# Graph network on one core: chunks padded to single tiles, so that a pair of tiles may straddle two chunks

### What does this kernel compute?

```python
h = relu(layernorm(x))
# layer 0: edge weights from a hyperbolic distance, weighted mean of neighbours
h0 = mobius_matvec(weight, h)
dist = sqdist(h0[src], h0[dst])
edge_e = exp(-leaky_relu(logmap0(1 / (1 + dist))))
out = segment_sum(edge_e * logmap0(h0)[dst], src) / segment_sum(edge_e, src)
x = x + proj(expmap0(elu(out)))
# layer 1: two linear maps with batch norm over all edges, sum, two over all nodes
h = relu(layernorm(x))
e = concat([h[src], h[dst], edge_attr])
m = bn_relu(e @ Wm1 + bm1)
m = bn_relu(m @ Wm2 + bm2)
u = concat([h, segment_sum(m, src)])
x = x + bn_relu(bn_relu(u @ Wu1 + bu1) @ Wu2 + bu2)
```

### What was edited?

Chunks are padded to whole single tiles, which makes 208 blocks. Tiles are still handled in pairs, and the second tile of a pair can now belong to the next chunk. A second half of the table holds, for each pair, 0 or 1: how much the second tile's chunk is above the first's. In the gather stages the second tile's table address is (chunk + step) times the width. In the summing stages the first product of a pair writes a region of two chunk widths (message columns, then columns of zeros), the second writes one width at a PSUM address worked out from the step, and one addition of two widths goes to the accumulator. The accumulators are one chunk longer. The loops leave the last four blocks outside instead of the last two.

```diff
-NPAIRS = (E + NCH * (2 * P - 1 + 7)) // (2 * P) + 1
-NBLK = -(-2 * NPAIRS // TB)
+NTILES = (E + NCH * (P - 1 + 7)) // P + 1
+NBLK = -(-NTILES // TB)
 NBLK += NBLK % 2
...
+Q4 = (NBLK - 1) // 4
+TAIL = NBLK - 4 * Q4
...
+        def steps_of(eng, t):
+
+            _, c = nc.values_load_multi_w_load_instructions(
+                ids[0:1, ds(t + HCOL * P, TB // 2)], engines=[eng.engine], min_val=0, max_val=1,
...
+            return c
...
                 def step(g, i, k, last=False, end=False):
                     consume(t, ot_rdy)
-                    chunks = chunks_of(t, k * (TB // 2))
+                    chunks, steps = chunks_of(t, k * (TB // 2)), steps_of(t, k * (TB // 2))
...
                             m = t.matmul(XS[h][:, n, 0:3 * D + 3], OT3[g % 2][:, o, :],
-                                         T0[:, ds(chunks[o // 2] * TW, 3 * D + 3)], start=True, stop=True)
+                                         T0x[:, ds((chunks[o // 2] + steps[o // 2]) * TW if o % 2 else chunks[o // 2] * TW, 3 * D + 3)], start=True, stop=True)
...
-                o = (q.AG2 if n % 2 else AG)[:, ds(chunks[n] * width, width)]
-                c0 = base + n // (TB // 4) * 512 + n % (TB // 4) * stride
-                v.tensor_tensor(o, o, ps[:, c0:c0 + width], ALU.add).then_inc(q.add, 1)
+                o = (q.AG2X if n % 2 else AGX)[:, ds(chunks[n] * width, 2 * width)]
+                c0 = base + pair_at(n, width)
+                v.tensor_tensor(o, o, ps[:, c0:c0 + 2 * width], ALU.add).then_inc(q.add, 1)
...
+        def pair_at(n, width):
+
+            each, half = 512 // (2 * width), TB // 4
+            bank = n // half * -(-half // each) + n % half // each
+            return bank * 512 + n % half % each * (2 * width)
+
+        def add_up(t, onehots, msg_at, pitch, zero_at, width, base, steps):
+
+            for n in range(TB):
+                o, m_at = base + pair_at(n // 2, width), msg_at + n * pitch
+                hot = onehots[:, n * P:(n + 1) * P]
+                if n % 2 == 0:
+                    step = zero_at - m_at
+                    pair = big[:, m_at:m_at + 2 * step].rearrange("p (k s) -> p k s", k=2)[:, :, 0:width]
+                    m = t.matmul(ps[:, o:o + 2 * width].rearrange("p (k s) -> p k s", k=2), hot, pair, start=True, stop=False)
+                else:
+                    m = t.matmul(ps[:, ds(steps[n // 2] * width + o, width)], hot, big[:, m_at:m_at + width], start=False, stop=True)
+                yield n, m
...
                     hold(t, "t", oh4[g], i * 3 + 3)
                     hold(t, "t", u0.freed[b], i * 2 + (1 + g // 2))
-                    for n in range(TB):
-                        o = b * 2048 + n // 2 * P
-
-                        m = t.matmul(ps[:, o:o + P], O4[g][:, n * P:(n + 1) * P],
-                                     G0[g][:, n * ROW:n * ROW + P], start=(n % 2 == 0), stop=(n % 2 == 1))
+                    steps = steps_of(t, (i * 4 + g) * (TB // 2))
+                    for n, m in add_up(t, O4[g], g0_at[g], ROW, g0_at[g] + TB * ROW, AGW, b * 2048, steps):
...
                 def sums(b, i):
+                    steps = steps_of(t, (i * 2 + b) * (TB // 2))
                     hold(t, "t", u1_msg[b], i + 1)
                     hold(t, "t", u1.oh[b], i * 2 + 2)
                     hold(t, "t", u1.freed[b], i + 1)
-                    for n in range(TB):
-                        o = AGS[b] + n // (TB // 2) * 512 + n // 2 % (TB // 4) * D
-                        m = t.matmul(ps[:, o:o + D], u1.O[b][:, n * P:(n + 1) * P],
-                                     MSG[b][:, n * D:(n + 1) * D], start=(n % 2 == 0), stop=(n % 2 == 1))
+                    for n, m in add_up(t, u1.O[b], msg_at[b], D, none_at, D, AGS[b], steps):
```

More of the change, by code:

```diff
@@ L35 @@
 SLOTS = NT * P
-NPR = NT // 2
-TCOL = -(-NPR // P)
+Q4 = (NBLK - 1) // 4
+TAIL = NBLK - 4 * Q4
+TCOL = -(-NT // P)
+TCOL += TCOL % 2
+HCOL = TCOL // 2
 ROW = 68
@@ L84, in build @@
         X = sb("X", [P, NCH, D])
-        HA = sb("HA", [P, NC * (D + AGW)])
+        HA = sb("HA", [P, NC * (D + AGW) + AGW])
         HB = HA[:, 0:NC * D]
         AG = HA[:, NC * D:NC * (D + AGW)]
+        AGX = HA[:, NC * D:NC * (D + AGW) + AGW]
         ids = sb("ids", [1, TCOL * P], I32)
@@ L140, in chunks_of @@
             _, c = nc.values_load_multi_w_load_instructions(
-                ids[0:1, ds(t, 8)], engines=[eng.engine], min_val=0, max_val=NC - 1,
+                ids[0:1, ds(t, TB // 2)], engines=[eng.engine], min_val=0, max_val=NC - 1,
                 skip_runtime_bounds_check_because="ids is clamped to NC - 1 where it is made")
+            return c
+        def steps_of(eng, t):
+            _, c = nc.values_load_multi_w_load_instructions(
+                ids[0:1, ds(t + HCOL * P, TB // 2)], engines=[eng.engine], min_val=0, max_val=1,
+                skip_runtime_bounds_check_because="every chunk has a tile, so two tiles in a row differ by 0 or 1")
             return c
@@ L522, in _ @@
                     if s == FULL:
-                        sp.wait_ge(s_v, 21)
+                        sp.wait_ge(s_v, 22)
                         sp.dma_start(ids_d.rearrange("(p c) -> p c", p=P), idc_i).then_inc(s_ld, 16)
                         sp.wait_ge(s_ld, 16)
-                        sp.dma_start(ids[0:1, :], ids_d.rearrange("(a n) -> a n", a=1)).then_inc(s_ld, 16)
-                        sp.wait_ge(s_ld, 32)
+                        for h in range(2):
+                            sp.dma_start(ids[0:1, h * HCOL * P:(h + 1) * HCOL * P].rearrange("a (p c) -> a p c", p=P),
+                                         ids_d.rearrange("(a p h c) -> h a p c", a=1, p=P, h=2)[h]).then_inc(s_ld, 16)
+                        sp.wait_ge(s_ld, 48)
             @block.vector
@@ L588, in _ @@
                 v.wait_ge(s_mm, 1)
-                link(v.tensor_scalar(tot_i, ps[:, 0:NC], float(2 * P - 1 + L - 1), None, ALU.add))
-                link(v.tensor_scalar(tot_i, tot_i, 8, 1, ALU.logical_shift_right, ALU.logical_shift_left))
+                link(v.tensor_scalar(tot_i, ps[:, 0:NC], float(P - 1 + L - 1), None, ALU.add))
+                link(v.tensor_scalar(tot_i, tot_i, 7, None, ALU.logical_shift_right))
                 link(v.tensor_copy(tiles, tot_i))
@@ L599, in _ @@
                 link(v.tensor_scalar(idc_i, idc, float(NC - 1), None, ALU.min))
-                assert k[0] == 21, k
+                link(v.tensor_tensor(idc_i[:, HCOL:], idc_i[:, HCOL:], idc_i[:, 0:HCOL], ALU.subtract))
+                assert k[0] == 22, k
                 count = [0]
@@ L808, in _ @@
                                  base=0, pattern=[[1, GJ], [-1, GJ]], channel_multiplier=0).then_inc(s_pool, 1)
-                gp.iota(tgrid_i, [[2, TCOL]], base=0, channel_multiplier=2 * TCOL).then_inc(s_pool, 1)
+                gp.iota(tgrid_i.rearrange("p (h c) -> p h c", h=2), [[1, 2], [2, HCOL]], base=0, channel_multiplier=TCOL).then_inc(s_pool, 1)
                 for b in range(2):
@@ L972, in build @@
         TW = 3 * D + 4
-        T0 = take(NC * TW // 2, BF16)
+        T0x = take((NC + 1) * TW // 2, BF16)
+        T0 = T0x[:, 0:NC * TW]
         T0w = T0.rearrange("p (c w) -> p c w", w=TW)
@@ L1007, in build @@
         s_oh, ot_rdy, s_e, slot_st = (sem(f"l0_{k}") for k in ("oh", "ot", "e", "slotst"))
-        PARTS = (0, 16, 32, 44, NBLK // 4)
+        PARTS = (0, 16, 32, 44, Q4)
         WPART = 16 * 4 * TB
@@ L1029, in each_block @@
                     part(q)
-            for g in range(NBLK % 4):
-                body(g, NBLK // 4, NBLK - NBLK % 4 + g, g == NBLK % 4 - 1, True)
+            for g in range(TAIL):
+                body(g, Q4, Q4 * 4 + g, g == TAIL - 1, True)
             if part is not None:
@@ L1079, in _ @@
                 each_block(sp, spread)
-                for g in range(NBLK % 4, 4):
+                for g in range(TAIL, 4):
                     sp.wait_ge(rec_in[g], 16)
-                for g in range(NBLK % 4):
+                for g in range(TAIL):
                     sp.wait_ge(kept[g], 16)
@@ L1132, in _ @@
                             store(g, PARTS[q + 1], PARTS[q + 1] * 4 + g)
-                for k in range(NBLK // 4 * 4 - 4, NBLK):
+                for k in range(Q4 * 4 - 4, NBLK):
                     store(k % 4, k // 4, k, k + 3 < NBLK)
@@ L1239, in _ @@
                 assert k[0] == 27
-                link(v.memset(AG, 0.0))
+                link(v.memset(AGX, 0.0))
                 v.wait_ge(s_a, 5)
@@ L1264, in __init__ @@
                 self.mm_start = 0
-                self.AG2 = take(NC * width)
+                self.AG2X = take((NC + 1) * width)
+                self.AG2 = self.AG2X[:, 0:NC * width]
                 self.rec = [take(TB * REC) for _ in range(2)]
@@ L1270, in __init__, with add_sums @@
                 self.add = sem(f"{name}_add")
-        def add_sums(v, q, b, i, k, width, stride, base):
+        def add_sums(v, q, b, i, k, width, base):
             chunks = chunks_of(v, k * (TB // 2))
```

(53 more changed lines are left out.)

### What did one profiled run look like?

The page is one execution under the profiler, slowest core; times in us unless marked ns, Lnnn a source line. Parts: engine busy times, 40 slices in busy tenths (PEclk is TensorE's granted clock), DMA queues, the critical chain, the costliest instruction groups (busy, mean ns, idle before and its releaser), DMA issues. The chain is left out here.

```text
span 14509.2 us, 190139 instructions
## 1 busy us (share of the span) xinstructions
PE 6055.6 (42%) x50077; PEld 5002.8 (34%) x50078; DVE 8188.4 (56%) x17598; ACT 4342.2 (30%) x8364; POOL 9916.9 (68%) x10589
## 2 busy tenths in 40 slices
PE   3555555511111111111179633333333333388998
PEld 3554555511111111101178522222222222236997
DVE  6999999743343334334388844444444444467776
ACT  1888888800000000000078500000000000054334
POOL 0666666677777777777767467777777777704774
PEclk6777777755555555555599866666666666699999
DMA  2000000033333333333344322222222222274332
GB/s 68 9 9 9 9 9 9 17 92 88 88 87 88 88 88 86 88 84 91 81 129 151 93 77 81 81 81 81 81 81 82 81 81 81 79 249 132 106 106 77
DMA packets 1142542, 1160.65 MB, mean 80 GB/s; under 512 B 688977, under 2 KB 832977, under 8 KB 1142226
## 3 DMA queue, kind: packets, MB, share of 16 engines
q1 hardware_dynamic: 845842, 680.39, 16.7%
q0 software_dynamic: 235008, 248.13, 8.6%
q10 hardware_dynamic: 61632, 231.44, 4.1%
HBM read 872.56 MB, written 286.75 MB: 80 GB/s over the span
## 5 line engine op out<-in xcount | busy, mean ns | idle before, releaser
L1611 POOL DMA_INDIRECT big<-b_d,big x3424 | 3276.2, 957 | 1223.1 <-issue 978.0
L1097 POOL DMA_INDIRECT big<-h_d,big x3424 | 3308.0, 966 | 1054.6 <-issue 989.9
L1151 PE MATMUL ps<-big 128*128 x3424 | 653.3, 371 | 3687.2 <-PEq L148 3685.0
L1151 PEld LDWEIGHTS ps<-big 128*128 128x128 bf16 x3424 | 500.8, 164 | 3839.5 <-issue 3839.5
L1685 PE MATMUL ps<-big 128*128 x3424 | 566.3, 317 | 2845.9 <-PEq L148 2845.9
L1182 DVE TENSOR_TENSOR HA<-big 128x1024 f32<-128x1024 f32 x214 | 262.2, 1225 | 2559.4 <-DVEq L148 2558.4
L1685 PEld LDWEIGHTS ps<-big 128*128 128x128 bf16 x3424 | 410.1, 156 | 3164.8 <-issue 3164.7
L1934 POOL TENSOR_SCALAR big<-iota_f,big 128x128 f32<-128x128 f32 x1498 | 877.7, 609 | 814.5 <-DMA big<-rec_d 499.7
L1724 DVE TENSOR_TENSOR big<-ps,big 128x1024 f32<-128x1024 f32 x214 | 262.1, 1225 | 2057.6 <-DVEq L148 2057.6
L786 ACT ACTIVATE big<-big 128x512 bf16<-128x512 bf16 x1984 | 1228.9, 708 | 280.7 <-ACTq L148 280.7
L1105 ACT ACTIVATE big<-big 128x16 int32<-128x16 f32 x214 | 49.3, 230 | 4203.2 <-ACTq L148 4179.1
(11 more groups left out here) (407 smaller groups left out, 14633.5 us busy)
## 6 DMA issues: line engine op xcount, KB each, us to landing
big<-e_d SPq DMA_DIRECT2D x428, 512.0 KB, 3.2
rows_d<-big ACTq DMA_DIRECT2D x214, 544.0 KB, 2.8
big<-rows_d SPq DMA_DIRECT2D x214, 544.0 KB, 3.3
HA<-slots_d SPq DMA_DIRECT2D x214, 512.0 KB
big<-slots_d SPq DMA_DIRECT2D x214, 512.0 KB
e_d<-big ACTq DMA_DIRECT2D x214, 512.0 KB
big<-rec_d SPq DMA_DIRECT2D x860, 64.0 KB, 3.0
big<-h_d,big POOLq DMA_INDIRECT x3424
```

Source lines behind the costliest of these rows:

```text
L1097: gp.indirect_dma_start(G[g][:, t * ROW:(t + 1) * ROW], None, h0_d, bass.IndirectOffsetOnAxis(idx[g][:, t:t + 1], 0)).then_inc(gath[g], 16)
L1151: m = t.matmul(XS[h][:, n, 0:3 * D + 3], OT3[g % 2][:, o, :], T0[:, ds(chunks[o // 2] * TW, 3 * D + 3)], start=True, stop=True)
L1611: gp.indirect_dma_start(G[g][:, t * D:(t + 1) * D], None, b_d, bass.IndirectOffsetOnAxis(idx[g % 2][:, t:t + 1], 0)).then_inc(gath[g], 16)
```

### How long did it take before?

| | us |
|---|---|
| median of 3 runs | 14502.01 |
| the profiled execution, its own time | 14510.89 |
| its span in the trace | 14509.2 |
| GpSimd busy in the span | 9916.9 (68%) |
| VectorE busy | 8188.4 (56%) |
| TensorE matmuls busy | 6055.6 (42%) |
| ScalarE busy | 4342.2 (30%) |

### What did the forecast say?

It took each stage's own limit to count, with no overlap across stages and GpSimd's issue limiting the gathers. From 14502 us it took 316 us of gain and added 125 us of costs: about 14310 us, range 14190 to 14470.

### What happened to the run time?

Run time went down by 1.6%.

The changed kernel takes 14275.44 us (median of 4 runs, 14269.78 to 14276.82), against 14502.05 us (median of 4) for the kernel before: ratio 0.9844, 95% interval 0.9831 to 0.9856. It is 1.6% faster. The span of the profiled execution fell from 14509.2 to 14275.1 us, by 234.1 us.

What follows compares the result with a forecast made beforehand.

Steps and rivals of the forecast that it cites:

- fewer blocks in the two gather stages: Both gather stages: GpSimd issues without a rest, so 96 fewer gathers in each save about 126 + 122 = 248 us.
- TensorE's second register load hides in the gather stages: Gather stages: TensorE is nearly idle there, so loading its second table of registers should hide; no cost counted.
- Six blocks fewer in the other stages: Summing stages: six blocks at 4.05 and 5.70 us each save 24 and 34 us; the statistics pass some 10 us.
- The price in the first summing stage: First summing stage: doubled VectorE additions and TensorE's register load after its waits cost +0.45 us a block, 94 us.
- the weak term: Summing stages: TensorE's load of eight registers each block, which no row times by itself.
- The rival of the forecast: Summing stages: load and address arithmetic bare on TensorE, 2 and 1 us a block, 624 us, about 14810 us; slower: chance 0.11.
- The second summing stage: Second summing stage: +0.15 us a block, 31 us; TensorE is busy 1147 of 1220 us, but loads before the waits.
- Column counts of the products cancel: Summing stages: matmul columns of 130 and 65 for 128 and 128, 128 and 64 for 64 and 64, about cancel.

### Why was the prediction right, and where its sizes were off?

The forecast was 14310 us, 1.3% faster, with a range of 14190 to 14470; the kernel took 14275.44 us. The direction, its cause and the range held. The kernel came out 35 us below the forecast mainly because the two summing stages cost 84 us where it had 125; the terms came out as follows.

**The main cause: fewer blocks in the two gather stages.** The forecast took 96 fewer gathers in each stage at 1.31 and 1.27 us of GpSimd's time, 248 us in all. The two stages shortened by 126.4 and 125.7 us, 252 us. When six empty blocks were added back to the changed kernel, and nothing else undone, the gain was gone: 14654.77 us, 1.0087 times the kernel before that ran beside it, with the two gather stages at 4354.9 and 4324.4 us where the kernel before has 4350.0 and 4318.2. GpSimd sets the pace of these stages, 20.3 and 20.2 us for the 16 gathers of a block with or without the change: in the first of them it is busy 3209.65 of 4223.6 us, and of the 1024.6 us that it stands idle between gathers 962.2 end in its own issue, not in a wait for another engine. The DMA engines are busy 0.37 of that time. The Trainium skill (Perfetto Trace Analysis, section "DMA Instruction — SWDGE (GPSIMD)") says that the profiled end of such an instruction is the end of descriptor generation, not of the data's movement; no run here tests that.

**TensorE's second register load hides in the gather stages: right.** The gather stages kept 20.31 and 20.16 us a block (20.33 and 20.18 before), so eight more registers a block and the sums for the table address cost nothing where TensorE is idle most of the time (busy 634 of 4223.6 us in the first).

**Six blocks fewer in the other stages: right.** At the kernel before's own pace they are worth 25 us in the first summing stage and 34 us in the second (the forecast had 24 and 34), and the statistics pass fell by 10.6 us (forecast 10). The per-block figures of the forecast, 4.05 and 5.70 us, came from windows that reached into neighbouring stages; cut at the stages' own starts they are 4.12 and 5.60.

**The price in the first summing stage: the right two causes, a size too large, and a missed coupling.** The forecast had +0.45 us a block, 94 us. Measured is +0.32 us (4.447 against 4.123), 67 us. Its two causes are VectorE's additions of two chunk widths and TensorE's load of eight steps behind the waits of a block. With the additions narrowed to one chunk width (what belongs to a pair's second chunk is left out) the stage took 895.5 us instead of 920.6, with the load taken away instead (every second product goes to the first chunk's place) 906.2 us, with both 855.0 us (4.13 us a block, as before the change).

They do not add up because they sit in two loops of nearly the same length. VectorE's loop is one-hots 1.94, additions about 1.93 and a wait for its own last addition, 0.66 us in the mean; the first two overlap by 0.08 us, so together they are 4.45 us, the stage's period. TensorE's first product starts 1.21 us after the end of the one-hots instead of 0.40, because of the load; in a block of the changed kernel its last products end only 0.27 us ahead of the fifth addition, which needs them. Shorten one, and the other holds the stage: with narrow additions VectorE waits 27.9 us for products (in 730 us; 0.8 in 760 before that), and with no load TensorE waits 102.1 us for VectorE's one-hots (in 730 us) where it had waited 117.3 us (in 760) for its own issue. With the load out of the way the wide additions alone cost 50 us, 0.24 us a block (905.3 against 855.0 us); the load behind the waits adds the other 15.

The forecast read VectorE as busy 662 of 866 us and so expected only a part of its longer additions to show. But VectorE already set the pace before the change: the trace shows it waiting only for its own last addition (119.2 us in 760), and TensorE waited for it. What kept the price down, at least in part, was that the additions overlap: at the forecast's 0.07 us for each of eight they would cost 0.56 us a block, and they cost 0.24. That the sum came out no further off is in part luck.

**The register load, called the weak term: now priced.** Behind the waits it delays the first product by 0.8 us a block (1.21 us after the one-hots instead of 0.40); moved ahead of the two waits it costs nothing (the stage takes 905.3 us, against 906.2 with no load, and 855.0 against 855.0 with narrow additions). The rival of the forecast, 2 us a block bare on TensorE and 14810 us in the end, did not happen. The Trainium skill (Runtime: NRT & Kernel Launch, section "Instruction fetch mechanics") gives about 200 ns a register for the register loads that the runtime injects. By its figure eight registers would be an estimated 1.6 us; the measured delay of 0.8 us for eight registers, here from a table in SBUF, is half of that.

**The second summing stage: a size too large.** The forecast had +0.15 us a block, 31 us; measured is 5.68 against 5.60 us, 17 us (1175.1 - 207 x 5.596). There the load stands ahead of the waits from the start. The same code of that stage took 1169.5 us in the run that moved the load of the first stage, 5.65 us a block, so the price is 11 to 17 us. With narrow additions the stage took 1168.8 and, in a second run, 1166.2 us, with no load 1172.8, with both 1170.5; the unchanged code itself differs by 6 us between two runs, so the cause of the price is not shown.

**Column counts of the products cancel: right in the sum, but not as counted.** The forecast set 61 columns fewer a pair in the first stage against 64 more in the second. The products' time moved in neither. The 16 products of a block took 3.81 us before and 3.76 us after in the first (7705.03 to 7708.79), and 3.68 us before and after in the second. With the load and the long additions out of the way the first stage ran at 4.13 us a block although its first products were 130 columns wide.

**A term that the forecast left out:** the part ahead of the first gather grew by 6.7 us (by 3 to 6 us in the five other runs with 208 blocks). It was not taken apart.

### What carries over to other kernels?

Price fewer units of work by the engine that paces each stage, and look there first: here 252 us came from GpSimd, whose work for a block is the same as before. Read from the waits, and not from the busy share, which engine paces a stage: VectorE was busy 82% of the first summing stage and set its pace. Here the price of letting units share a boundary fell on the stage whose loops were already level. There two small costs in two such loops gave 25 and 14 us when removed one by one and 66 us together; test such costs together as well as alone. Try register loads ahead of a block's waits: in the first summing stage that move alone, with nothing left out, took 15 us off (920.6 to 905.3 us). The 66 us are no gain to be had, as narrow additions leave out part of the sums.

### What did the runs show of the hardware that was not expected?

A load of eight registers on TensorE from a table in SBUF leaves no record of its own: it shows as idle "issue", 117.3 us in 760 us of the stage, and as a first product 1.21 us after its inputs instead of 0.40. With the load moved ahead of the waits "issue" falls to 0.3 us, and TensorE waits 102.7 us for VectorE's one-hots instead.

Doubling the width of an fp32 addition from PSUM cost little: 65 columns took 0.22 us and 130 columns 0.28 us, by an estimate from these two about 1 ns a column on top of a fixed 0.15 us. In a row of such additions the next starts before the record of the last ends (7703.74, 7703.94), so eight of them, from the first start to the last end, grew from 1.5 to 1.6 us to 1.9 to 2.0 us.

The time of the fp32 products did not follow their columns. A pair of 130 and 65 columns took 0.45 us (7703.41 to 7703.86). The 16 products of a block took 3.76 us at 130 and 65 columns and 3.81 us at 128 and 128, and 3.68 us both at 128 and 64 and at 64 and 64 in the second summing stage.

With six empty blocks more, the statistics pass, whose code was the same, took 2.46 us a block instead of 2.36 (526.0 us and 490.0 us). The number of blocks is not the reason by itself, as the kernel before has 214 too and took 500.6 us. In the slower pass TensorE stood idle 53.8 us ahead of its products where it had 29.4 us in the kernel before. No run tells why.
